# The last gate and up tile on 128 partitions, one down product earlier, h's first part and the first output group on other engines

## The chip, the cores and the metric

The kernel runs on all 8 cores of one Trainium2 chip, one launch. The metric is the device time of the slowest core in microseconds, as the median of several runs. A second number is the span of one profiled execution, from a core's first to its last instruction.

## The reference, cut to what matters

The input `x` is 2 x 512 x 1024; each core owns 128 of its 1024 tokens. The first layer normalizes a token, rounds it and the context (1024 x 1024 for each batch) to 8-bit integers, multiplies them and adds the product to `x`. The second layer is a quantized feed-forward block:

```python
x = x * jax.lax.rsqrt(jnp.mean(x * x, axis=-1, keepdims=True) + EPS) * rmsnorm_weight
q, s = _quant_act(x)            # per token: s = max|x| / 127, q = round(x / s)
Wgq, wsg = _quant_w(Wg)         # per row of Wg, Wu (2752 x 1024) and Wd (1024 x 2752)
gate = (q @ Wgq.T) * s * wsg.T
up   = (q @ Wuq.T) * s * wsu.T
h = silu(gate) * up             # 128 tokens x 2752 on a core
q2, s2 = _quant_act(h)
out = (q2 @ Wdq.T) * s2 * wsd.T # 128 x 1024, added to x
```

Every core reads all the weights and quantizes them itself, 33.8 MB in f32, beside its context of 4 MB.

## The kernel before

**Gate and up weights.** The 2752 rows of `Wg` and `Wu` come in 22 tiles. Tile i holds 128 rows of both, side by side in one partition: 2 x 1024 floats. The last one, tile 21, has only 64 rows left, so it lies on 64 partitions. A tile passes through five engines: SyncE loads it into one of 8 slots (`load_w`, L250); VectorE takes the two maxima of a row (`w_max`, L502) and their reciprocals (L509); GpSimd scales and rounds each half to int8 (`round_w`, L304); TensorE transposes pairs of int8 as f16 words (`turn_w`, L685) into one of three PSUM slots `tp`; ScalarE empties the slot to bf16 (`empty_w`, L354). Four tiles make a chunk of 512 columns; there are six chunks, the last with 192 columns (tiles 20 and 21). TensorE multiplies a chunk's gate half and its up half while the next chunk's tiles are turned (`project`, L757), and before each half spreads the row maxima over the partitions with f32 transposes (`fill_w_rows`, L716), which ScalarE reads (L374).

**From gate and up to h.** VectorE scales the gate product (`gate`, L519), ScalarE applies silu (L390), GpSimd multiplies by the up row scales (`weigh_silu`, L310), VectorE multiplies by the up product (`hidden`, L527) and takes h's maxima (L532). After the last maximum three small instructions (L613 to L615) make h's scale and release `h_coef`. ScalarE then rounds h to int8 in two parts, columns 0 to 1535 and 1536 to 2751 (L447), TensorE turns them (`turn_q2`), ScalarE empties them into `q2T`.

**Down weights.** `Wd` is loaded in 8 row tiles d(0) to d(7), 128 x 2752, d(7) in two halves (L269, L273). VectorE takes the maximum of a tile (`d_max`, L604) and its reciprocal (L609), GpSimd rounds it in two parts (`round_d`, L317), TensorE turns the parts, ScalarE empties them into `wdT` (L354), and `down(j)` (L774) multiplies: 22 matmuls for 128 output columns. A `down(j)` waits until ScalarE has emptied both parts of d(j); `down(6)` is such a one. For d(7) the work is split: VectorE rounds and empties the first part (L662, L667), GpSimd and ScalarE the second (L317, L464).

**Order.** Every engine runs its own list in the order written; semaphores tie them together. TensorE's list near the end is: turn d(0), d(1), both q2 parts, then for j = 2 to 6 turn d(j) followed by `DOWNS` products, so that `down(0)` follows d(2) and `down(4)`, `down(5)` both follow d(6); then the first part of d(7), the row scales of output columns 512 to 895, the second part of d(7), `down(6)`, the last row scales, `down(7)`. VectorE's list is: `w_max` 21, d_max(0), gate and hidden of chunks 4 and 3, d_max(1), gate(5), hidden(4), d_max(2), hidden(5), h's scale, d_max(3) to d_max(7), then d(7)'s work. GpSimd rounds d(0) to d(6) in order, then the second part of d(7).

**Output.** The columns leave in three groups: 0 to 511, 512 to 895, 896 to 1023. For the first, ScalarE copies the product out of PSUM with h's scale (L458), GpSimd multiplies by the row scales (L344) and adds `x` (L346). The other two are VectorE's (`finish`: L623 scales, L626 adds). SyncE stores each group (L276), in that order.

## Time and profile before

| | us |
|---|---|
| median of 3 runs (lowest, highest) | 141.42 (141.31, 143.28) |
| the profiled execution, time | 141.85 |
| its longest span, core 6 | 139.1 |
| its shortest span, core 2 | 136.8 |
| busy on the slowest core: DVE, ACT, POOL, PE | 103.2, 95.7, 89.1, 81.9 |
| DMA, mean over the span | 282 GB/s |

PE is TensorE, DVE VectorE, ACT ScalarE, POOL GpSimd, SP SyncE. Every core has its own zero of time, at its first instruction. A busy time is a sum over stages with different limits, so it doesn't say which engine a stage waits for; for that, one reads the chain of waits and the timeline of the stage. The time of the profiled execution is 2.75 us above its longest span.

### The profile page before, as it was taken

To read this page: it belongs to the slowest core of one execution; us is meant where nothing else is said; L and a number is where in the kernel's file an instruction comes from. 1 tells how busy PE (TensorE), PEld (TensorE's weight loads), DVE (VectorE), ACT (ScalarE), POOL (GpSimd) and SP (SyncE) were. 2 spreads that over 40 slices of the span, in tenths; PEclk is the share of its full clock that TensorE was granted. 3 is DMA by queue.
4 is the path that set the end of the run, shared out by engine and by line. 5 is a ranking of instruction groups with operands and counts; after the bars stand their busy time and mean duration, and the time that the engine had idled before them with its cause. 6 is when DMAs were issued, how large, how long until landed. Compare 5 with 4: busy or idle time off the path is not lost.

```text
span 139.0 us, 2221 instructions; the slowest of 8 cores (136.8 to 139.1 us)
## 1 busy us (share of the span) xinstructions
PE 81.9 (59%) x655; PEld 53.7 (39%) x655; DVE 103.2 (74%) x113; ACT 95.7 (69%) x86; POOL 89.1 (64%) x91
## 2 busy tenths in 40 slices
PE   0501861951015169835965974985994316998990
PEld 0400320330002054522633543553453215998980
DVE  0550070465899998998699999799598999999493
ACT  4059938255853633999299499599666799699960
POOL 4004639660029297759779959999909956888670
PEclk9999999599555556985698698697799755579999
DMA  3999999999999999999999999999999999810004
GB/s 108 224 309 297 337 342 321 339 344 288 372 330 344 280 346 332 318 356 323 335 335 328 318 349 248 196 395 402 283 310 329 333 333 328 310 76 5 0 2 151
DMA packets 5706, 39.19 MB, mean 282 GB/s; under 512 B 768, under 2 KB 1024, under 8 KB 1536
## 3 DMA queue, kind: packets, MB, share of 16 engines
q1 hardware_dynamic: 5552, 39.06, 86.8%
q8 instruction: 5, 0.08, 0.2%
q14 instruction: 5, 0.04, 0.1%
q10 hardware_dynamic: 144, 0.01, 0.1%
HBM read 38.54 MB, written 0.52 MB: 281 GB/s over the span
## 4 chain that ended last, share of the span: by engine, by line
DVE 33%; PE 19%; issue 17%; DMA 11%; POOL 10%; ACT 6%; SPq 1%; DVEq 1%; POOLq 0%; ACTq 0%
DVE w_amax L502 13%; DVE d_amax L604 11%; DMA w_slots<-w_gate_up 11%; PE gu L757 7%; POOL w_int L304 7%; PE tp L685 3%; ACT w_words L354 3%; PE y_acc L757 3%; DVE h_max L532 2%; PE gu L736 2%; PE y_acc L736 2%; POOL g_buf L310 2%; PE y_acc L774 2%; PE row_ps L716 2%; ACT g_buf L390 1%
## 5 line engine op out<-in xcount | busy, mean ns | idle before, releaser
L354 ACT ACTIVATE w_words<-tp 128x2048 bf16<-128x2048 int8 (+1 forms) x22 | 40.0, 1836 | 20.8 <-PE tp L685 20.8
L304 POOL TENSOR_SCALAR w_int<-w_slots,w_inv 128x1024 int8<-128x1024 f32 x24 | 26.5, 1118 | 17.7 <-DVE w_inv L509 16.2
L502 DVE TENSOR_REDUCE w_amax<-w_slots 128x2 f32<-128x2050 f32 x12 | 27.2, 2284 | 13.6 <-DMA w_slots<-w_gate_up 13.6
L685 PE MATMUL tp<-ident,w_int 128*128 128x128 f16 (+1 forms) x176 | 16.0, 236 | 17.9 <-POOL w_int L304 17.9
L317 POOL TENSOR_SCALAR w_slots<-w_words,d_inv 128x1216 int8<-128x1216 f32 (+1 forms) x15 | 21.6, 1453 | 5.4 <-DVE d_inv L609 5.4
L304 POOL TENSOR_SCALAR w_int<-wdT,w_inv 128x1024 int8<-128x1024 f32 (+1 forms) x20 | 22.0, 1116 | 4.6 <-DVE w_inv L509 4.2
L502 DVE TENSOR_REDUCE w_amax<-wdT 128x2 f32<-128x2050 f32 (+1 forms) x10 | 22.6, 2282 | 0.8 <-DMA wdT<-w_gate_up 0.8
L685 PEld LDWEIGHTS tp<-ident,w_int 128*128 128x128 f16 (+1 forms) x176 | 12.0, 105 | 24.3 <-issue 22.7
L604 DVE TENSOR_REDUCE d_amax<-w_words 128x1 f32<-128x2753 f32 x7 | 21.1, 3017 | 0.0
L354 ACT ACTIVATE wdT<-tp 128x1536 bf16<-128x1536 int8 (+2 forms) x15 | 19.1, 1330 | 2.4 <-PE tp L685 2.3
L757 PE MATMUL gu<-w_words,qT 128*128 128x512 bf16 x48 | 15.2, 474 | 0.9 <-ACT w_words L354 0.9
L296 POOL TENSOR_SCALAR wdT<-wdT 128x1024 bf16<-128x1024 uint8 x8 | 8.2, 1043 | 11.2 <-ACT wdT L368 11.1
L685 PE MATMUL tp<-ident,w_slots 128*128 128x128 f16 (+1 forms) x99 | 9.8, 253 | 8.2 <-POOL w_slots L317 4.5
L757 PE MATMUL y_acc<-w_words,qT 128*128 128x512 bf16 (+1 forms) x48 | 11.9, 401 | 2.3 <-ACT w_words L354 2.3
L368 ACT ACTIVATE wdT<-w_words,prm,cst 128x1024 uint8<-128x1024 f32 x8 | 9.7, 1233 | 4.5 <-DMA w_words<-ctx 4.5
L774 PE MATMUL y_acc<-wdT,q2T 128*128 128x128 bf16 (+1 forms) x154 | 11.4, 240 | 0.5 <-ACT q2T L354 0.5
L685 PEld LDWEIGHTS tp<-ident,w_slots 128*128 128x128 f16 (+1 forms) x99 | 7.9, 116 | 9.5 <-issue 9.5
L774 PEld LDWEIGHTS y_acc<-wdT,q2T 128*128 128x128 bf16 (+1 forms) x154 | 10.6, 109 | 0.7 <-issue 0.7
L310 POOL TENSOR_TENSOR g_buf<-g_buf,w_rows 128x512 f32<-128x512 f32 (+1 forms) x6 | 6.9, 1153 | 4.9 <-ACT g_buf L390 4.9
L374 ACT ACTIVATE w_rows<-row_ps 128x512 f32<-128x512 f32 (+3 forms) x15 | 8.1, 541 | 1.3 <-PE row_ps L716 1.3
L736 PE MATMUL gu<-wdT,ones 128*128 128x512 bf16 x16 | 6.6, 502 | 4.1 <-POOL wdT L296 4.1
L685 PE MATMUL tp<-ident,wdT 128*128 128x128 f16 x8 | 1.2, 299 | 13.1 <-ACT wdT L427 7.7
(99 smaller groups left out, 106.6 us busy)
## 6 DMA issues: line engine op xcount, KB each, us to landing
w_slots<-w_gate_up SPq DMA_DIRECT2D x12, 1024.0 KB, 13.3
w_words<-w_down SPq DMA_DIRECT2D x7, 1376.0 KB, 19.3
wdT<-w_gate_up SPq DMA_DIRECT2D x9, 1024.0 KB, 12.9
w_words<-ctx SPq DMA_DIRECT2D x4, 1024.0 KB, 13.9
w_words<-w_down SPq DMA_DIRECT2D x2, 688.0 KB, 18.4
x_t<-x SPq DMA_DIRECT2D x1, 512.0 KB, 3.6
wdT<-w_gate_up SPq DMA_DIRECT2D x1, 512.0 KB, 14.3
out<-yw SPq DMA_DIRECT2D x1, 256.0 KB, 2.1
```

What stands on the lines that cost most here:

```text
L296: pool.tensor_scalar(ctx_q[:, k, :], ctx_int[:, k % CI, :], -CENTRE, 1.0, ALU.add, ALU.mult)\
L304: pool.tensor_scalar(w_int[0:rows(i), i % WQ, n * D:(n + 1) * D], w_floats(i)[:, n * D:(n + 1) * D], w_inv[0:rows(i), i, n:n + 1], Q_MAX7, ...
L310: pool.tensor_tensor(g_buf[:, c % 2, 0:cols], g_buf[:, c % 2, 0:cols], w_rows[:, c % 2, 1, 0:cols], ALU.mult)\
L317: pool.tensor_scalar(d_int[:, j % 2, part_cols(g)], d_stage[j][:, part_cols(g)], d_inv[:, j:j + 1], Q_MAX7, ALU.mult, ALU.mult).then_inc(d ...
L354: nc.scalar.activation(dst, turned(n, blocks, width, dt), ACT.Copy, bias=bias).then_inc(tp_emptied, 1)
L368: nc.scalar.activation(ctx_int[:, k % CI, :], ctx_pair[k // 2][:, k % 2 * D:(k % 2 + 1) * D], ACT.Identity, bias=prm[:, 3:4], scale=cst[:, ...
L502: nc.vector.tensor_reduce(w_amax[0:rows(i), i, :], with_pads, AX_X, ALU.max, apply_absolute_value=True).then_inc(w_maxed, 1)
L604: nc.vector.tensor_reduce(d_amax[:, j:j + 1], d_padded[j], AX_X, ALU.max, apply_absolute_value=True).then_inc(d_clamped, 1)
L685: last = nc.tensor.transpose(tp[0:cols, n % TPS, b * P:b * P + part], words[:, at:at + cols], ident16[0:part, 0:part])
L736: last = nc.tensor.matmul(acc[:, half, :], lhs, ctx_q[:, k, half * BANK:(half + 1) * BANK], start=(k == 0), stop=(k == KS - 1))
L757: ins = nc.tensor.matmul(gate_up[c][:, n, 0:cols], qT[:, k, :], wT[c][:, n, k, :], start=(k == 0), stop=(k == KD - 1))
L774: last = nc.tensor.matmul(y, q2T[0:pair_rows(k), k, :], wdT[0:pair_rows(k), k, j * P:(j + 1) * P], start=(k == 0), stop=(k == 2 * IB - 1))
```

## The change

Tile 21 is laid out in its own tensor, 64 rows of `Wg` above 64 rows of `Wu`: 128 partitions of 1024 floats. So it has one maximum a partition, one rounding, four transposes; ScalarE empties its gate columns and its up columns in two copies, each half a transposed block wide. The row maxima of this tile are spread first, at a column shift, and tile 20's are written over what lies left of them. GpSimd rounds the first part of h, behind its wait for `h_coef` and ahead of d(2). `down(4)` follows the turning of d(5). The first output group is scaled by VectorE in one instruction straight from PSUM, between its rounding and its emptying of d(7); ScalarE's copy and GpSimd's multiplication go, GpSimd's addition stays.

The diff, without its unchanged lines:

```diff
@@ -57,17 +57,17 @@
-    assert D == 2 * BANK and SK == D and KD == KS and D % PAIR == 0 and I % 2 == 0
+    assert 2 * I_LAST == P and D == 2 * BANK and SK == D and KD == KS and D % PAIR == 0 and I % 2 == 0
...
-    wgu_d = nc.dram_tensor("w_gate_up", [I, 2, D], F32, kind="ExternalInput").ap()
+    wgu_d = nc.dram_tensor("w_gate_up", [(IT - 1) * P, 2, D], F32, kind="ExternalInput").ap()
+    w_end_d = nc.dram_tensor("w_gate_up_end", [2 * I_LAST, D], F32, kind="ExternalInput").ap()
...
-    def rows(i):
-        return P if i < IT - 1 else I_LAST
+    END = IT - 1
@@ -161,7 +161,7 @@
-            return w_slot[i % WS][0:rows(i), PAD:PAD + 2 * D]
+            return w_slot[i % WS][:, PAD:PAD + (2 * D if i < END else D)]
@@ -211,7 +211,7 @@
-        y_copied, first_scaled, first_made = sem("y_copied"), sem("first_scaled"), sem("first_made")
+        first_scaled, first_made = sem("first_scaled"), sem("first_made")
@@ -224,7 +224,7 @@
-        DOWNS = (1, 1, 1, 1, 2)
+        DOWNS = (1, 1, 1, 2, 1)
@@ -247,8 +247,8 @@
-                sp.dma_start(w_floats(i), wgu_d[i * P:i * P + rows(i), :, :].rearrange("i n d -> i (n d)"))\
-                    .then_inc(w_in[i % WS], 16)
+                src = wgu_d[i * P:(i + 1) * P, :, :].rearrange("i n d -> i (n d)") if i < END else w_end_d
+                sp.dma_start(w_floats(i), src).then_inc(w_in[i % WS], 16)
@@ -300,9 +300,9 @@
-                for n in range(2):
-                    pool.tensor_scalar(w_int[0:rows(i), i % WQ, n * D:(n + 1) * D], w_floats(i)[:, n * D:(n + 1) * D],
-                                       w_inv[0:rows(i), i, n:n + 1], Q_MAX7, ALU.mult, ALU.mult).then_inc(w_rounded, 1)
+                for n in range(2 if i < END else 1):
+                    pool.tensor_scalar(w_int[:, i % WQ, n * D:(n + 1) * D], w_floats(i)[:, n * D:(n + 1) * D],
+                                       w_inv[:, i, n:n + 1], Q_MAX7, ALU.mult, ALU.mult).then_inc(w_rounded, 1)
@@ -337,11 +337,12 @@
+                if j == 1:
+                    pool.wait_ge(h_coef, 1)
+                    pool.tensor_scalar(h_int[:, part_cols(0)], h[:, part_cols(0)], m2[:, 1:2], 1.0, ALU.mult, ALU.mult)\
+                        .then_inc(h_rounded[0], 1)
...
-            pool.wait_ge(y_copied, 1)
-            pool.wait_ge(row_read, row_no["d", 0] + 1)
-            pool.tensor_tensor(y_buf[:, first], y_buf[:, first], d_rows[:, first], ALU.mult).then_inc(first_scaled, 1)
@@ -355,7 +356,14 @@
-                empty(("w", i), wT_pairs[i // PER][:, :, :, i0:i0 + rows(i)], 2 * DB, rows(i))
+                if i < END:
+                    empty(("w", i), wT_pairs[i // PER][:, :, :, i0:i0 + P], 2 * DB)
+                    return
+                act.wait_ge(tp_filled, turn_no["w", i] + 1)
+                for n in range(2):
+                    half = turned(turn_no["w", i], DB)[:, :, :, n * I_LAST:(n + 1) * I_LAST]
+                    ins = nc.scalar.activation(wT_pairs[i // PER][:, n * DB:(n + 1) * DB, :, i0:i0 + I_LAST], half, ACT.Copy)
+                ins.then_inc(tp_emptied, 1)
@@ -443,9 +451,8 @@
-            for g in range(len(parts)):
-                nc.scalar.activation(h_int[:, part_cols(g)], h[:, part_cols(g)], ACT.Copy, scale=m2[:, 1:2])\
-                    .then_inc(h_rounded[g], 1)
+            nc.scalar.activation(h_int[:, part_cols(1)], h[:, part_cols(1)], ACT.Copy, scale=m2[:, 1:2])\
+                .then_inc(h_rounded[1], 1)
@@ -454,8 +461,6 @@
-            act.wait_ge(down_mm, PER)
-            nc.scalar.activation(y_buf[:, 0:PER * P], y_flat[:, 0:PER * P], ACT.Copy, scale=s2[:, 0:1]).then_inc(y_copied, 1)
@@ -498,15 +503,16 @@
-                with_pads = w_slot[i % WS][0:rows(i), PAD - 1:PAD - 1 + 2 * (D + 1)].rearrange("p (n d) -> p n d", n=2)
-                nc.vector.tensor_reduce(w_amax[0:rows(i), i, :], with_pads, AX_X, ALU.max,
+                halves = 2 if i < END else 1
+                with_pads = w_slot[i % WS][:, PAD - 1:PAD - 1 + halves * (D + 1)].rearrange("p (n d) -> p n d", n=halves)
+                nc.vector.tensor_reduce(w_amax[:, i, 0:halves], with_pads, AX_X, ALU.max,
...
-                part = slice(0, rows(i1 - 1))
-                nc.vector.reciprocal(w_inv[part, i0:i1, :], w_amax[part, i0:i1, :]).then_inc(w_coef, i1 - i0)
+                halves = 2 if i1 <= END else 1
+                nc.vector.reciprocal(w_inv[:, i0:i1, 0:halves], w_amax[:, i0:i1, 0:halves]).then_inc(w_coef, i1 - i0)
@@ -661,6 +667,10 @@
+            dve.wait_ge(down_mm, PER)
+            dve.wait_ge(row_read, row_no["d", 0] + 1)
+            nc.vector.scalar_tensor_tensor(out=y_buf[:, 0:PER * P], in0=y_flat[:, 0:PER * P], scalar=s2[:, 0:1],
+                                           in1=d_rows[:, 0:PER * P], op0=ALU.mult, op1=ALU.mult).then_inc(first_scaled, 1)
@@ -688,9 +698,9 @@
-                words = w_int[0:rows(i), i % WQ, :].bitcast(F16)
-                turn(("w", i), rows(i), (w_rounded, 2 * i + 1, words[:, 0:D // 2], D // 2),
-                     (w_rounded, 2 * i + 2, words[:, D // 2:D], D // 2))
+                words = w_int[:, i % WQ, :].bitcast(F16)
+                halves = range(2 if i < END else 1)
+                turn(("w", i), P, *((w_rounded, 2 * i + n + 1, words[:, n * D // 2:(n + 1) * D // 2], D // 2) for n in halves))
@@ -712,18 +722,19 @@
-                for b, (column, part) in enumerate(columns):
-                    last = nc.tensor.transpose(row_ps[:, b * P:b * P + part], column.to_broadcast([part, P]),
-                                               ident32[0:part, 0:part])
+                for at, column in columns:
+                    last = nc.tensor.transpose(row_ps[:, at:at + P], column.to_broadcast([P, P]), ident32[:, :])
...
-                fill_rows(("w", c, n), w_maxed, chunk_tiles(c)[-1] + 1,
-                          [(w_amax[0:rows(i), i, n:n + 1], rows(i)) for i in chunk_tiles(c)])
+                columns = [(i % PER * P, w_amax[:, i, n:n + 1]) for i in chunk_tiles(c) if i < END]
+                if END in chunk_tiles(c):
+                    columns.insert(0, (END % PER * P - n * I_LAST, w_amax[:, END, 0:1]))
+                fill_rows(("w", c, n), w_maxed, chunk_tiles(c)[-1] + 1, columns)
...
-                fill_rows(("d", n), d_clamped, j1, [(d_amax[:, j:j + 1], P) for j in range(j0, j1)])
+                fill_rows(("d", n), d_clamped, j1, [((j - j0) * P, d_amax[:, j:j + 1]) for j in range(j0, j1)])
@@ -840,7 +851,10 @@
-    w_gate_up = np.ascontiguousarray(np.stack([np.asarray(L0_ffn_Wg), np.asarray(L0_ffn_Wu)], axis=1))
+    Wg, Wu = np.asarray(L0_ffn_Wg), np.asarray(L0_ffn_Wu)
+    whole = I // P * P
+    w_gate_up = np.ascontiguousarray(np.stack([Wg[:whole], Wu[:whole]], axis=1))
+    w_gate_up_end = np.ascontiguousarray(np.concatenate([Wg[whole:], Wu[whole:]], axis=0))
@@ -848,6 +862,7 @@
-                        "params": params, "w_gate_up": w_gate_up, "w_down": w_down})
+                        "params": params, "w_gate_up": w_gate_up,
+                        "w_gate_up_end": w_gate_up_end, "w_down": w_down})
```

## Rows read from the trace of the kernel before

**Rows 1.** Spans and granted clocks of the cores, whole run.

```profile
core 3: 139.0 us, clock 0.803
...
core 6: 139.1 us, clock 0.802
```

**Rows 2.** Timeline of core 6, 94 to 107: start, length, engine, line, shapes, [idle before].

```profile
94.52 2.27 DVE L502 TENSOR_REDUCE w_amax<-wdT 64x2 f32<-64x2050 f32 x1
...
100.55 0.60 PE L685 MATMUL tp<-ident,w_int 64*128 64x64 f16 x8
...
100.93 0.69 DVE L519 TENSOR_TENSOR g_buf<-gu,w_rows 128x512 f32<-128x512 f32 x1 [0.58 <-PE gu L757]
...
106.37 0.75 DVE L527 SCALAR_TENSOR_TENSOR h<-gu,s_act,g_buf 128x512 f32<-128x512 f32 x1 [0.40 <-POOL g_buf L310]
```

**Rows 3.** Timeline of core 3, 105 to 107 us.

```profile
105.90 0.75 DVE L527 SCALAR_TENSOR_TENSOR h<-gu,s_act,g_buf 128x512 f32<-128x512 f32 x1
```

**Rows 4.** Timeline of core 6, 108 to 130 us, h's scaling to d's copies.

```profile
108.09 5.58 POOL L317 TENSOR_SCALAR w_slots<-w_words,d_inv 128x1536 int8<-128x1536 f32 x4
...
113.15 2.77 ACT L447 ACTIVATE w_slots<-h,m 128x1536 int8<-128x1536 f32 x2 [0.19 <-DVE m L615]
...
114.86 0.80 PE L685 MATMUL tp<-ident,w_slots 128*128 128x128 f16 x6 [3.39 <-ACT w_slots L447]
...
115.83 2.56 ACT L354 ACTIVATE q2T<-tp 128x1536 bf16<-128x1536 int8 x2
...
116.57 2.80 POOL L317 TENSOR_SCALAR w_slots<-w_words,d_inv 128x1536 int8<-128x1536 f32 x2 [2.90 <-DVE d_inv L609]
...
118.74 2.50 PE L774 MATMUL y_acc<-wdT,q2T 128*128 128x128 bf16 x22 [0.54 <-ACT q2T L354]
...
119.86 2.80 POOL L317 TENSOR_SCALAR w_slots<-w_words,d_inv 128x1536 int8<-128x1536 f32 x2 [0.49 <-DVE d_inv L609]
...
121.95 7.53 ACT L354 ACTIVATE wdT<-tp 128x1536 bf16<-128x1536 int8 x6 [1.10 <-PE tp L685]
```

**Rows 5.** Groups by line and shape, core 6, from 88 us: busy, mean ns.

```profile
L317 POOL TENSOR_SCALAR w_slots<-w_words,d_inv 128x1536 int8<-128x1536 f32 x7 | 10.8, 1545 | 5.4 <-DVE d_inv L609 5.4
...
L374 ACT ACTIVATE w_rows<-row_ps 128x512 f32<-128x512 f32 x4 | 2.4, 610 | 0.0
```

**Rows 6.** Timeline of core 6, 129 us to the end.

```profile
129.67 2.62 PE L774 MATMUL y_acc<-wdT,q2T 128*128 128x128 bf16 x44
...
130.02 1.04 DVE L662 TENSOR_SCALAR w_slots<-w_words,d_inv 128x1536 int8<-128x1536 f32 x1 [0.18 <-DVE d_inv L609]
...
130.07 2.05 POOL L317 TENSOR_SCALAR w_slots<-w_words,d_inv 128x1216 int8<-128x1216 f32 x1 [0.82 <-DVE d_inv L609]
...
132.13 0.50 PE L685 MATMUL tp<-ident,w_slots 128*128 128x128 f16 x6
...
132.73 1.76 DVE L667 CAST wdT<-tp 128x1536 bf16<-128x1536 int8 x1 [1.68 <-PE tp L685]
...
133.07 1.39 PE L774 MATMUL y_acc<-wdT,q2T 128*128 128x128 bf16 x22
...
135.37 0.95 DVE L626 TENSOR_TENSOR yw<-yw,x_t 128x384 f32<-128x384 f32 x1
```

**Rows 7.** Timeline of core 3, 129 us to the end.

```profile
129.70 2.62 ACT L354 ACTIVATE wdT<-tp 128x1536 bf16<-128x1536 int8 x2
...
132.62 1.40 PE L774 MATMUL y_acc<-wdT,q2T 128*128 128x128 bf16 x22
...
134.91 1.29 DVE L626 TENSOR_TENSOR yw<-yw,x_t 128x384 f32<-128x384 f32 x1
...
136.12 0.34 DVE L623 SCALAR_TENSOR_TENSOR yw<-gu,s,w_rows 128x128 f32<-128x128 f32 x1
```

**Rows 8.** Timeline of core 0, the add of output columns 512 to 895.

```profile
133.70 0.56 DVE L626 TENSOR_TENSOR yw<-yw,x_t 128x384 f32<-128x384 f32 x1
```

**Rows 9.** Busy time by engine, granted clock, DMA share, GB/s; core 3.

```profile
122.00:124.00 2.00, 2.00 (x28) 2.00 (x26) 1.89 (x3) 2.00 (x2) 1.50 (x2) 0.68 0.25 105
```

## The prediction

> **What bounds the kernel now.** I read the cores first. The eight spans lie within 2.3 us, cores 3 and 6 are the longest [rows 1], so a gain counts only as far as both have it. Then the chain of waits back from the last instruction, and the timeline beside it. Up to about 122 us the DMA engines are full; in core 3 their share then falls to 0.25 [rows 9], before VectorE takes the maxima of d(7) near 125.8. So the last 30 us are no longer set by loads. There the chain runs through VectorE's row maxima of the down weights, one after the other: GpSimd gets a new tile every 3.29 us (119.86 less 116.57) and sits idle 0.49 us before each [rows 4]. After the last maximum the chain turns through GpSimd, TensorE, VectorE's emptying of d(7) and the last two products [rows 6].
>
> Two more limits lie close behind. ScalarE makes six copies in 7.53 us from 121.95 with no pause [rows 4]. In core 3 it ends d(6)'s copies at 129.70 + 2.62 = 132.32, and `down(6)`, which waits for them, starts at 132.62 [rows 7]. After an earlier ScalarE copy TensorE needed 0.35 us to start (115.83 + 2.56 = 118.39 to 118.74) [rows 4]. By that, `down(6)` in core 3 could not have started earlier, whatever TensorE did before it. This decides my sum.
>
> **The end tile.** VectorE's maximum of tile 21 takes 2.27 us for 2050 elements [rows 2]. With 1025 it lies between half, 1.1, and no gain; I take half, as this long reduction's time goes with its length. But the instruction after d_max(0), gate(4), already waits 0.58 us for TensorE's chunk 4 [rows 2], and that product depends on tiles up to 19 and on the turning of tile 20, none of which moves. The 1.1 us turn into a longer wait there. On GpSimd two roundings become one, about 1.1 us less, equally covered: tile 21 is turned only after that product. TensorE's eight transposes of 0.60 us [rows 2] become four: 0.3 us off the path to `weigh_silu(4)` and hidden(4). ScalarE's two copies of 512 elements cost 2 x 0.61 [rows 5] against one of 1024, which must lie between 0.61 and 1.22: at most 0.6 more, likely 0.2, and they start 0.3 earlier; uncovered, they take back the 0.3. The wider f32 transposes add at most two times 0.1. Hidden(4) waited 0.40 for GpSimd in core 6 [rows 2], while core 3 shows no wait worth a mark there [rows 3]. So VectorE's whole later chain comes 0.3 us earlier in core 6 (bounds 0 and 0.4) and 0.1 in core 3 (0 to 0.2). The load moves the same 512 KB in twice as many rows, behind it the queue is long: nothing, with 0.2 as the bound.
>
> **h's first part on GpSimd.** ScalarE did both parts in 2.77 us from 113.15, and TensorE turned the first at 114.86 [rows 4]. GpSimd needs 1.545 for such a form [rows 5], as much as ScalarE did, so the turning starts at the same time within 0.1. It is over at 115.66, ScalarE's copy began at 115.83: parallel work gains at most 0.2, and the copies' 2.56 us stay. I take 0. The price stands in GpSimd's queue: d(1) and d(2) took 5.58 us from 108.09, ending at 113.67, followed by an idle 2.90 [rows 4]. Now d(2) waits for h's scale and for h: GpSimd is at 114.7 after h, at 117.5 after d(2), 0.9 late for d(3), whose second part is done at 120.3. TensorE takes d(3) only after `down(0)`, 118.74 + 2.50 = 121.24 [rows 4]. Hidden. The delay shrinks by 0.49 a tile, so d(5) is on time. Without this cover it would cost up to 0.9.
>
> **down(4) moved up.** The two products take from 129.67 to 132.13, 1.23 us each [rows 6]. With one of them ahead of d(6), where TensorE waits for GpSimd anyway, the turning of d(7) could start 1.23 earlier. Its words are ready when VectorE's rounding ends, 130.02 + 1.04 = 131.06 [rows 6]: 0.95 earlier. GpSimd's second part ends at 130.07 + 2.05 = 132.12 [rows 6]; its turning (before at 132.79, 0.28 ahead of `down(6)`) could start at 132.25, so `down(6)` at 132.53 instead of 133.07: 0.54, and 0.3 more by VectorE's earlier chain, 0.84 in all. ScalarE allows less. In core 6 its six copies end at 129.48 [rows 4], the row read adds 0.5 and d(6)'s two copies 2.6 of core 3's kind [rows 7]: 132.45 with what overlaps. Less 0.3, plus 0.35, `down(6)` starts at 132.5: gain 0.6. In core 3, by the same limit, only the 0.1 is left. Bounds: 0.1 and 0.84.
>
> **The first output group.** ScalarE's copy and GpSimd's multiplication (about 0.8 and 1.3) lie beside the path. VectorE takes over with one instruction over 512 columns from PSUM; its like took 0.75 [rows 2]. It goes between 131.06 and 132.73, where VectorE is idle 1.68 [rows 6]. With the turning some 0.9 earlier it ends at 131.85, about when d(7)'s words come. At most 0.1 is exposed, and that not to `down(7)`, 1.57 behind `down(6)`. What it waits for, `down(3)` and the first row scales, is long there. GpSimd's addition now falls near 132 instead of over VectorE's. That addition of columns 512 to 895 took 1.29 in core 3, 0.95 in core 6 [rows 6, 7], 0.56 in core 0 [rows 8]. In core 3 `down(7)` ends at 132.62 + 1.57 + 1.40 = 135.59, yet the last scaling starts at 136.12 [rows 7]; with the usual 0.17 it would at 135.76. Gain 0.36; in core 6 under 0.1, as there the product is as late as VectorE. The Trainium skill (SBUF — State Buffer, Who interferes with whom) says that a VectorE instruction with two SBUF inputs is blocked for the whole of a GpSimd instruction that reads SBUF. By that rule core 3's addition simply stood until GpSimd was done and the whole difference to core 0 goes, as in my sum; if the two only shared the port, part of it could stay.
>
> **Sum.** Core 6: 0.6 + 0.05, to 138.45. Core 3: 0.1 + 0.36, to 138.55. The longest span falls from 139.1 to 138.55, by 0.55. The profiled execution of 141.85 would be 141.3; it lies 0.4 above the median of 141.42, from which I get 140.87, said as 140.9. By the bounds the gain lies between 0 (nothing early, all covers just missed) and 1.2 (0.84 + 0.36), 141.4 to 140.2.
>
> **Rivals.** First, *no change*. VectorE's new scaling could hold up GpSimd's last rounding, as L662 does: that rounding took 2.05 beside it [rows 6], while two parts take 2.80 elsewhere [rows 4]. For 0.75 more, `down(6)` starts at 132.9 in core 6 and at about 132.7 in core 3; what is left is 0.2, giving 141.2. Against it: the new instruction reads its first input from PSUM and isn't L662's kind. The same time comes out where the emptying's two copies take the transposes' gain. By the Trainium skill's rule above (one SBUF input, no two-port mode) this blocking would not happen at all. Chance 0.15, 141.2 to 141.6.
>
> Second, *the end tile's 1.1 us get through*. VectorE's maxima near the end have no pause, so what it is early before gate(4) counts in full if TensorE's chunk 4 isn't the wait. For: the wait is only 0.58 [rows 2], and differs between cores. Against: it is a wait, and its product doesn't start earlier. It gives 0.55 + 1.1, 139.8. Chance 0.11.
>
> Third, *slower: TensorE at half clock for longer*. It stands idle 3.39 us before h's turning [rows 4], and its clock is then at the low level: `down(0)` takes 2.50 at 1.2 GHz against 1.39 for a product at 2.4 [rows 4, 6]. Core 3's mean of 0.68 from 122 to 124 [rows 9] shows the rise within that stretch. GpSimd's detour leaves more of a hole between h's turning and that of d(2). If the rise comes one product later, that product costs 1.1 more and d's turning 0.5 (0.80 for six against 0.50) [rows 4, 6], and ScalarE's unbroken copies start that much later: 1.6 less 0.55 is 1.05 slower, 142.5. It decides once the rise falls behind the next product's start. The skill (TensorE: Matmul & The Clock Gate, What's actually happening) has the rate follow how busy TensorE has been recently; by it holes alone could do this. Against it: the work from `down(0)` on is unbroken as before, and the hole closes before it. Chance 0.08.
>
> My forecast, 140.4 to 141.2, has 0.62; 0.04 is left for loads that fall otherwise, half to each side of 2%. The range takes forecast and no change and most of the second rival: 139.9 to 141.7, with some 0.16 outside. Over 2% (2.8 us, about what this kernel's measurement can tell from no change) lies hardly anything: faster 0.03, same 0.94, slower 0.03.
>
> **What would show it.** Tile 21's maximum near 1.2 us, with gate(4)'s wait longer by about 1.1, not VectorE's chain; hidden(4) 0.1 to 0.3 earlier, with it all maxima. GpSimd's h part of 1.5 us and d(3) late by 0.9, d(5) not. The first turning of d(7) about 0.9 earlier, VectorE's scaling of 0.75 in front of its emptying, `down(6)` right behind ScalarE's d(6) copies. VectorE's addition of 384 columns at 0.56. I am wrong if `down(6)` starts well before ScalarE's copies plus 0.3, if VectorE's chain moves by a microsecond, or if the clock's rise moves by a product.

## The result, and the profile after

The changed kernel takes 140.04 us (median of 20 runs, 138.68 to 141.70) against 141.62 for the kernel before in the same comparison (20 runs, 140.59 to 143.28). The ratio is 0.9875, with 0.985 to 0.9901 as its interval: 1.77 us faster (0.0125 of 141.6), between 1.4 and 2.1. My median of 140.9 stood for a gain of 0.55. The direction is right and the time lies in the range, but the gain is more than twice the forecast, above even the 1.2 that the bounds allowed: two terms of the sum were missing, and a third was too small. The profiled execution below took 141.70, the longest of the twenty; its longest span is 139.1, in core 4.

The first half of the changed kernel's trace reads as forecast. Timeline of core 6 after the change, VectorE and GpSimd:

```profile
91.77 1.21 DVE L508 TENSOR_REDUCE w_amax<-wdT 128x1 f32<-128x1025 f32 x1
...
99.96 0.69 DVE L525 TENSOR_TENSOR g_buf<-gu,w_rows 128x512 f32<-128x512 f32 x1 [3.41 <-PE gu L768]
...
104.92 0.74 DVE L533 SCALAR_TENSOR_TENSOR h<-gu,s_act,g_buf 128x512 f32<-128x512 f32 x1
...
111.75 1.54 POOL L342 TENSOR_SCALAR w_slots<-h,m 128x1536 int8<-128x1536 f32 x1 [2.42 <-DVE m L621]
113.39 11.12 POOL L317 TENSOR_SCALAR w_slots<-w_words,d_inv 128x1536 int8<-128x1536 f32 x8
```

Tile 21's maximum takes 1.21 us where [rows 2] had 2.27, and gate(4) waits 3.41 where it waited 0.58. That is more than the 1.1 saved, as in this run VectorE's maximum of tile 20 had no wait for its load either (in core 6 of before it had one of 2.74). In the mean of the eight cores gate(4) starts at 99.69 before and at 99.63 after. One execution can't settle by this whether anything got through, as the same mean lies anywhere between 98.1 and 99.7 in the kernels below, which differ little up to there; the layout alone settles it, below. Hidden(4), 5.44 behind gate(4) in [rows 2], is now 4.96 behind it, and no wait is marked on it. In core 3, where none was marked before either [rows 3], it moves from 5.19 to 4.96. GpSimd takes h's part in 1.54 and then runs without a gap where it had 0.49 before each tile [rows 4].

The second half holds what I missed. Timeline of core 3 after the change, from VectorE's rounding of d(7) to the end (span 137.3):

```profile
128.64 1.04 DVE L668 TENSOR_SCALAR w_slots<-w_words,d_inv 128x1536 int8<-128x1536 f32 x1 [0.17 <-DVE d_inv L615]
128.69 2.05 POOL L317 TENSOR_SCALAR w_slots<-w_words,d_inv 128x1216 int8<-128x1216 f32 x1 [0.82 <-DVE d_inv L615]
...
128.90 2.63 ACT L355 ACTIVATE wdT<-tp 128x1536 bf16<-128x1536 int8 x2
129.61 0.74 DVE L672 SCALAR_TENSOR_TENSOR yw<-y_acc,s,w_rows 128x512 f32<-128x512 f32 x1
...
130.72 1.26 POOL L347 TENSOR_TENSOR yw<-yw,x_t 128x512 f32<-128x512 f32 x1
130.73 1.76 DVE L677 CAST wdT<-tp 128x1536 bf16<-128x1536 int8 x1 [0.39 <-PE tp L695]
...
131.67 1.39 PE L785 MATMUL y_acc<-wdT,q2T 128*128 128x128 bf16 x22 [0.34 <-ACT wdT L355]
...
132.05 3.71 SPq L276 DMA_DIRECT2D out<-yw  x3
...
133.01 1.39 PE L785 MATMUL gu<-wdT,q2T 128*128 128x128 bf16 x22
...
133.96 0.56 DVE L632 TENSOR_TENSOR yw<-yw,x_t 128x384 f32<-128x384 f32 x1
134.58 0.35 DVE L629 SCALAR_TENSOR_TENSOR yw<-gu,s,w_rows 128x128 f32<-128x128 f32 x1
135.03 0.29 DVE L632 TENSOR_TENSOR yw<-yw,x_t 128x128 f32<-128x128 f32 x1
```

And the same stretch of core 3 before the change, its lines that do not stand in [rows 7] (span 139.0):

```profile
132.28 1.76 DVE L667 CAST wdT<-tp 128x1536 bf16<-128x1536 int8 x1 [1.68 <-PE tp L685]
...
134.18 1.39 PE L774 MATMUL gu<-wdT,q2T 128*128 128x128 bf16 x22
...
134.51 1.27 POOL L346 TENSOR_TENSOR yw<-yw,x_t 128x512 f32<-128x512 f32 x1
...
135.85 1.43 SPq L276 DMA_DIRECT2D out<-yw  x3
...
136.56 0.29 DVE L626 TENSOR_TENSOR yw<-yw,x_t 128x128 f32<-128x128 f32 x1
```

Core 7 of the kernel before, VectorE's rounding of d(7), ScalarE's copies of d(6) and `down(6)`:

```profile
127.91 2.63 ACT L354 ACTIVATE wdT<-tp 128x1536 bf16<-128x1536 int8 x2
128.79 1.04 DVE L662 TENSOR_SCALAR w_slots<-w_words,d_inv 128x1536 int8<-128x1536 f32 x1 [0.18 <-DVE d_inv L609]
131.85 1.40 PE L774 MATMUL y_acc<-wdT,q2T 128*128 128x128 bf16 x22
```

Take `down(6)` first. After, it starts 3.03 us behind VectorE's rounding, and 0.14 behind the end of ScalarE's copies (128.90 + 2.63 = 131.53) in seven of the eight cores: ScalarE is its limit. Before, it starts 3.05 to 3.07 behind the rounding in all eight cores, while ScalarE's copies end anywhere from 0.30 us ahead of it (core 3) to 1.31 (core 7, 127.91 + 2.63 = 130.54): there TensorE's own list was the limit, the two products and both turnings one behind the other, and ScalarE stood close behind it. Measured from the rounding, the moved product brings `down(6)` only 0.03 in core 3 and 0.01 in core 6.

But `down(7)` follows `down(6)` by 1.34 after and by 1.56 before (134.18 less 132.62 of [rows 7]). Before, VectorE's cast of d(7) ended at 132.28 + 1.76 = 134.04, just ahead of `down(7)`: that product waited for it, though no wait is marked on it. The distance from the cast's end to `down(7)` is 0.14 or 0.15 in all eight cores before, and 0.3 to 0.5 after. VectorE's addition takes 0.56 instead of 1.29. And the three stores of SyncE, which before all went out from 135.85 on, now begin at 132.05. From VectorE's last end to the end of the span it is 139.0 less 136.85, 2.15, before, and 137.3 less 135.32, 1.98, after.

I cut each core's trace at gate(4) and at VectorE's last end. The stretch between (called the tail) is 36.12 us before and 35.28 after in the median core (after, seven of the eight lie within 0.02); what follows it (called the end) is 2.34 and 2.05 in the mean of the eight cores. A second measure is each kernel's span averaged over the eight cores and all its runs: 137.22 before (83 runs) and 136.00 after (32 runs), each within about 0.1. The ratios leave out disturbed executions, 16 of these 32 and 17 of those 83, while the medians and this mean keep them, and as that selection is uneven I compare small effects by the mean over all; without them the mean spans are 137.21 and 135.68, 1.53 apart. The mean's difference, 1.22, is about what tail and end give, 0.84 + 0.3; of the 1.53, 0.4 would be left over.

### The profile page after: what moved, and what is told of

Same layout as the page of the kernel before. It is cut to its first block, busy times and chain, and to the rows that moved or that the text cites. A ratio compares the mean times of both kernels' runs of the same rounds, so it can differ in the third digit from the quotient of the medians.

```text
span 139.1 us, 2205 instructions; the slowest of 8 cores (133.7 to 139.1 us)
## 1 busy us (share of the span) xinstructions
PE 81.5 (59%) x645; PEld 54.5 (39%) x651; DVE 102.0 (73%) x114; ACT 93.9 (68%) x85; POOL 88.3 (64%) x90
## 2 busy tenths in 40 slices
DMA packets 5770, 39.19 MB, mean 282 GB/s; under 512 B 768, under 2 KB 1024, under 8 KB 1664
## 4 chain that ended last, share of the span: by engine, by line
PE 24%; DVE 24%; issue 19%; DMA 13%; ACT 9%; POOL 6%; SPq 1%; DVEq 1%; POOLq 0%; ACTq 0%
DVE w_amax L508 15%; DMA w_words<-ctx 13%; PE gu L768 6%; PE y_acc L785 5%; PE tp L695 4%; ACT w_words L355 3%; POOL w_int L304 2%; PE y_acc L768 2%; PE y_acc L747 2%; DVE d_amax L610 2%; PE gu L747 2%; POOL w_slots L317 2%; ACT wdT L355 2%; DVE h_max L538 2%; PE row_ps L726 2%
## 5 line engine op out<-in xcount | busy, mean ns | idle before, releaser
L355 ACT ACTIVATE w_words<-tp 128x2048 bf16<-128x2048 int8 x21 | 39.0, 1874 | 19.5 <-PE tp L695 19.5
L695 PE MATMUL tp<-ident,w_int 128*128 128x128 f16 x172 | 16.1, 239 | 18.1 <-POOL w_int L304 18.1
L304 POOL TENSOR_SCALAR w_int<-wdT,w_inv 128x1024 int8<-128x1024 f32 x19 | 21.0, 1120 | 4.9 <-DVE w_inv L515 3.2
L695 PEld LDWEIGHTS tp<-ident,w_int 128*128 128x128 f16 x172 | 12.2, 106 | 24.3 <-issue 22.5
L508 DVE TENSOR_REDUCE w_amax<-wdT 128x2 f32<-128x2050 f32 (+1 forms) x10 | 21.5, 2175 | 0.0
L768 PE MATMUL gu<-w_words,qT 128*128 128x512 bf16 x45 | 14.2, 470 | 2.0 <-ACT w_words L355 1.8
L768 PE MATMUL y_acc<-w_words,qT 128*128 128x512 bf16 (+1 forms) x46 | 11.1, 391 | 3.0 <-ACT w_words L355 2.7
L747 PE MATMUL gu<-wdT,ones 128*128 128x512 bf16 x15 | 7.2, 574 | 3.9 <-POOL wdT L296 3.9
L768 PEld LDWEIGHTS gu<-w_words,qT 128*128 128x128 bf16 x48 | 5.5, 117 | 8.5 <-issue 6.1
```

The source lines that it names most:

```text
L304: pool.tensor_scalar(w_int[:, i % WQ, n * D:(n + 1) * D], w_floats(i)[:, n * D:(n + 1) * D], w_inv[:, i, n:n + 1], Q_MAX7, ALU.mult, ALU.m ...
L355: nc.scalar.activation(dst, turned(n, blocks, width, dt), ACT.Copy, bias=bias).then_inc(tp_emptied, 1)
L508: nc.vector.tensor_reduce(w_amax[:, i, 0:halves], with_pads, AX_X, ALU.max, apply_absolute_value=True).then_inc(w_maxed, 1)
L695: last = nc.tensor.transpose(tp[0:cols, n % TPS, b * P:b * P + part], words[:, at:at + cols], ident16[0:part, 0:part])
L747: last = nc.tensor.matmul(acc[:, half, :], lhs, ctx_q[:, k, half * BANK:(half + 1) * BANK], start=(k == 0), stop=(k == KS - 1))
L768: ins = nc.tensor.matmul(gate_up[c][:, n, 0:cols], qT[:, k, :], wT[c][:, n, k, :], start=(k == 0), stop=(k == KD - 1))
```

## The experiments

**First question: which part brought it, and was it the load?** After the result my theory L was that the end tile's load was the hidden gain: on 64 partitions it had slowed the DMA engines. Its rival T was that the last stretch brought it. Four kernels, all built from the two above.

*The layout alone*: the change without the lines below.

```diff
-        DOWNS = (1, 1, 1, 1, 2)
+        DOWNS = (1, 1, 1, 2, 1)
...
+                if j == 1:
+                    pool.tensor_scalar(h_int[:, part_cols(0)], ...)
...
+            nc.vector.scalar_tensor_tensor(out=y_buf[:, 0:PER * P], ...)
```

> The kernel before with the new layout of tile 21 alone (load, maximum, rounding, transposes, two copies); the product's place, h and the first group as before. Theory L (the old load of 64 partitions x 8 KB held up the DMA engines, the new one of 128 x 4 KB doesn't): the stretch before gate(4) shrinks, VectorE's wait for tile 20 goes, the span falls by 1.0 to 1.5 us (ratio 0.990 to 0.993), most of the whole change's 1.77. Theory T (the gain lies in the three edits near the end): at most 0.3 us (ratio above 0.997). My sum of the prediction: 0.1 to 0.3 us.

Measured: 141.41 us, ratio 0.9972 (0.9942 to 1.0002). Tail 36.00, end 2.47, mean span 137.19. VectorE in core 3:

```profile
90.77 1.21 DVE L510 TENSOR_REDUCE w_amax<-wdT 128x1 f32<-128x1025 f32 x1
...
98.93 0.69 DVE L527 TENSOR_TENSOR g_buf<-gu,w_rows 128x512 f32<-128x512 f32 x1 [3.40 <-PE gu L766]
```

*The three others alone*: exactly those lines on the old layout.

> The kernel before with the three other edits (down(4) moved up, h's first part on GpSimd, first output group on VectorE), tile 21 in its old layout. Theory L: only what the tail gives, 0.4 to 0.6 us (ratio 0.996 to 0.997), VectorE still waits for tile 20 in most cores. Theory T: 1.4 us or more (ratio 0.990 or less).

Measured: 140.86 us, ratio 0.9911 (0.9874 to 0.9949), between what T and L had said and much nearer to T. Tail 35.40, end 1.98, mean span 136.20. VectorE in core 3:

```profile
92.23 2.27 DVE L500 TENSOR_REDUCE w_amax<-wdT 64x2 f32<-64x2050 f32 x1
...
100.35 0.69 DVE L517 TENSOR_TENSOR g_buf<-gu,w_rows 128x512 f32<-128x512 f32 x1 [2.29 <-PE gu L759]
```

With the short tile gate(4) waits 3.40, with the long one 2.29: the 1.1 us turn into wait, one for one, and the mean span of the layout alone is the kernel before's (137.19 against 137.22). Only core 0 of the kernel before shows no wait at gate(4), so that there a part of the 1.1 could have got through. The layout is worth 0.12 of tail, the three others 0.72; together the 0.84 of the whole.

*The load alone*: the same 512 KB as 128 rows of 4 KB. The work on the tile stays on 64 partitions, so half of its columns hold what the slot held before, and the last 64 columns of h are not the reference's; shapes and instructions are those of the kernel before.

```diff
+                sp.dma_start(w_slot[(IT - 1) % WS][:, PAD:PAD + D], w_end_d)
```

> The kernel before, but tile 21 is loaded as 128 partitions x 4 KB (the same 512 KB); every instruction on it is as before, on 64 partitions, so half of its columns hold what the slot held, and the last 64 columns of h are not those of the reference. This takes the load's shape apart from the work on the tile. Theory L: 0.9 to 1.3 us faster (ratio 0.991 to 0.994), DMA rate between 84 and 92 us above 300 GB/s instead of some 240. Rival C (the gain is VectorE's, GpSimd's and TensorE's shorter work on tile 21): no change, ratio 1.000 within 0.002.

*The load over all partitions, twice as large*: 128 rows of 8 KB, the lower ones zeros.

```diff
-                sp.dma_start(w_floats(i), wgu_d[i * P:i * P + rows(i), :, :]...)
+                sp.dma_start(w_slot[i % WS][:, PAD:PAD + 2 * D], wgu_d[i * P:(i + 1) * P, :, :]...)
```

> The kernel before, but tile 21's load is padded with zero rows to a whole tile: 128 partitions x 8 KB, 1024 KB instead of 512; the work on it stays on 64 partitions. If the load's partition span sets its cost (theory L), twice the bytes cost nothing: ratio 0.995 to 1.002, and the rate between 84 and 92 us stays above 300 GB/s. If bytes alone count, 512 KB more at some 330 GB/s put every later load 1.6 us back: ratio 1.004 to 1.011.

Measured: 141.75 us (ratio 0.9983, 0.9946 to 1.0021) and 141.64 (1.0008, 0.9972 to 1.0043); mean spans 137.41 and 137.24. Windows of core 3; the last two columns are the DMA engines' busy share and GB/s. The kernel before:

```profile
84.00:88.00 4.00, 2.50 (x15) 1.77 (x16) 3.90 (x4) 4.00 (x4) 4.00 (x4) 0.72 1.06 240
88.00:92.00 4.00, 4.00 (x25) 2.19 (x24) 2.09 (x2) 2.38 (x3) 4.00 (x5) 0.86 0.99 243
92.00:96.00 4.00, 2.15 (x25) 1.44 (x24) 3.76 (x5) 3.75 (x5) 3.96 (x6) 1.00 1.01 416
```

The load alone:

```profile
84.00:88.00 4.00, 3.93 (x16) 2.23 (x17) 3.90 (x4) 3.12 (x3) 4.00 (x4) 0.58 1.02 340
88.00:92.00 4.00, 3.62 (x36) 2.48 (x35) 3.75 (x5) 3.01 (x3) 4.00 (x6) 1.00 0.99 322
92.00:96.00 4.00, 2.18 (x17) 1.49 (x16) 3.89 (x3) 4.00 (x4) 3.96 (x4) 0.77 0.98 322
```

At the same full share the engines move 240 GB/s while the 64-row load is among the transfers, and 340 without it; from 84 to 88 us it is 198 to 267 in the eight cores against 323 to 356. L's first half holds so far. But the next stretch runs at 416 against 322: over the 16 us from 84 on it is 303 against 325, so about half of the loss is made up for by then. The Trainium skill (SBUF — State Buffer, Door 1: The DMA port swizzle) has partitions 0 to 63 reach only half of SBUF's ports; the rates here agree. And what is left of it is covered: the mean spans with the reshaped load are 137.41, 137.24 and, with the whole layout, 137.19, against 137.22. Where VectorE does wait for tile 20, as in core 3 of the kernel before (1.91), gate(4)'s wait is shorter by as much: 1.91 + 0.33 against the 2.29 above. L fell as a cause.

**Second question: which of the three others, and is it the tail or the end?** Each undone alone in the changed kernel, so a part's worth is read from the whole (changed kernel: tail 35.28, end 2.05, mean span 136.00).

*The products back*: `DOWNS = (1, 1, 1, 1, 2)`.

> The changed kernel with down(4) back behind the turning of d(6). My theory now: the moved product frees not down(6), which waits for ScalarE's copies of d(6), but VectorE's emptying of d(7), on which down(7) waited before. So the emptying starts 0.6 us later after VectorE's rounding of d(7) (2.7 instead of 2.1), down(7) falls 1.6 us behind down(6) again instead of 1.34, and the tail from gate(4) to VectorE's last instruction grows by 0.2 to 0.3 us from 35.28; the last store still lands 2.0 us after it. Rival (the prediction's terms: down(6) gains by the move): tail longer by 0.6 or more, by a later down(6).

Measured: 140.52 us, ratio 0.9914 (0.9859 to 0.9969). Tail 35.54, end 2.02, mean span 136.42. Core 3:

```profile
129.12 1.76 DVE L677 CAST wdT<-tp 128x1536 bf16<-128x1536 int8 x1 [1.02 <-PE tp L695]
129.46 1.39 PE L785 MATMUL y_acc<-wdT,q2T 128*128 128x128 bf16 x22
...
131.03 1.39 PE L785 MATMUL gu<-wdT,q2T 128*128 128x128 bf16 x22
```

The cast is late again and `down(7)` is 1.57 behind `down(6)` again, right at its end (129.12 + 1.76 = 130.88). `down(6)` is 3.06 behind VectorE's rounding again, 0.03 later. Together this is 0.26, and nearly all of it is the term I left out.

*h's first part back on ScalarE*: ScalarE's loop over both parts again.

> The changed kernel with both parts of h back on ScalarE. My theory: the first part is as quick on either engine, ScalarE then stands idle until it is turned; q2T's copies end within 0.2 us of the same place, tail 35.2 to 35.4. Rival P (the parallel rounding is what makes the tail shorter): 0.4 us longer or more. Rival G (GpSimd's detour costs): tail shorter than 35.1.

Measured: 140.53 us, ratio 0.9918 (0.9875 to 0.9961). Tail 35.28, end 2.05, mean span 136.23. The tail of the median core is that of the changed kernel to 0.01: where h is rounded makes no difference there. The mean span is 0.23 longer, with 0.14 as the standard error of that difference, so a small cost is neither shown nor excluded.

*The first group back* on ScalarE and GpSimd:

```diff
+            nc.scalar.activation(y_buf[:, 0:PER * P], y_flat[:, 0:PER * P], ACT.Copy, ...)
+            pool.tensor_tensor(y_buf[:, first], y_buf[:, first], d_rows[:, first], ALU.mult)
-            nc.vector.scalar_tensor_tensor(out=y_buf[:, 0:PER * P], ...)
```

> The changed kernel with the first output group back on ScalarE's copy and GpSimd's two instructions. My theory: this group is the main part of the gain. GpSimd's addition falls on VectorE's addition of columns 512 to 895, which becomes 1.0 to 1.3 us instead of 0.56, so the tail is 0.4 to 0.8 us longer; and the group's store goes out 3 to 4 us later, just ahead of the last two, so the span ends 2.2 to 3.0 us after VectorE's last instruction instead of 2.0. Together 0.7 to 1.2 us in the mean span of the cores. Rival (the prediction's terms): at most 0.4 us, and nothing behind VectorE's last instruction.

Measured: 141.24 us, ratio 0.9973 (0.9924 to 1.0022). Tail 36.00, end 2.45, mean span 136.98: this part alone is worth 1.0 by the mean spans. Core 3:

```profile
130.41 1.26 POOL L350 TENSOR_TENSOR yw<-yw,x_t 128x512 f32<-128x512 f32 x1
130.64 1.44 DVE L637 TENSOR_TENSOR yw<-yw,x_t 128x384 f32<-128x384 f32 x1
131.74 1.60 SPq L276 DMA_DIRECT2D out<-yw  x3
132.01 0.34 DVE L634 SCALAR_TENSOR_TENSOR yw<-gu,s,w_rows 128x128 f32<-128x128 f32 x1
```

VectorE's addition starts while GpSimd's runs and ends 0.41 behind it (132.08 against 131.67); the kernel before shows 0.42 (134.91 + 1.29 against 134.51 + 1.27). An addition that takes 0.56 alone was held by GpSimd's: wherever the two overlap in this kernel, the kernel before and the layout alone, it ends 0.41 to 0.44 behind GpSimd's, whether it took 0.95 or 1.44. The parts of the tail (0.12, 0.26 and 0.72) add up to more than its 0.84, because with the old group it is GpSimd's addition that sets the end: the layout alone, with the late `down(7)`, and this kernel, with the early one, both have a tail of 36.00.

*The first store late*: all as changed, but SyncE holds the 256 KB store until the second group is ready.

```diff
             for n, (j0, j1) in enumerate(d_groups):
-                sp.wait_ge(*((y_made, n) if n else (first_made, 1)))
+                if n == 0:
+                    sp.wait_ge(first_made, 1)
+                sp.wait_ge(y_made, max(n, 1))
```

> The changed kernel, but SyncE holds the first group's store back until the second group is made, as it came out before; nothing else is changed. If the three stores in a row are what stretches the end, the span ends 2.2 to 3.0 us after VectorE's last instruction instead of 1.95 to 2.26, 0.3 us more in the mean of the cores, with the tail up to there at 35.28 as it was. If the stores don't hinder each other: no change.

Measured: 140.79 us, ratio 0.9968 (0.9925 to 1.001). Tail 35.26, unchanged; end 2.68, mean span 136.82. Core 3 (span 137.4), timeline and then its DMA issues (the last number is us from issue to landing):

```profile
134.06 1.31 SPq L278 DMA_DIRECT2D out<-yw  x3
134.49 0.29 DVE L634 TENSOR_TENSOR yw<-yw,x_t 128x128 f32<-128x128 f32 x1
```

```profile
out<-yw SPq DMA_DIRECT2D x1, 64.0 KB, 1.9
```

The same row of the changed kernel, core 3:

```profile
out<-yw SPq DMA_DIRECT2D x1, 64.0 KB, 1.5
```

The last issue is over 0.59 behind VectorE's end (0.44 in the changed kernel), and the 64 KB take 1.9 us to land against 1.5. In the eight cores they take 1.7 to 2.0, against 1.5 or 1.6 in six cores of the changed kernel (1.9 in the other two). So the time of the *first* store counts though its data waits for no one: issued with the others it costs the end 0.6, 0.15 of it in core 3 by SyncE's later last issue and 0.4 by the landing. The kernel before, with its three stores in a row, did a part of this.

**Third question: is the long wait at gate(4) worth anything?** The layout leaves VectorE idle 3.4 us there, as much as a maximum of the down weights takes. Four kernels run together, the changed one again among them.

*The changed kernel again.*

> The changed kernel itself, once more, beside the next three and with the spans of all cores of the kernel before on the same chip. The tail (from gate(4) to VectorE's last instruction) is 0.85 us shorter and the stretch behind it 0.3 to 0.4, so the mean span of the cores should be 1.15 to 1.3 us below the kernel before's. If it is 1.6 or more, something ahead of gate(4) belongs to the change that the profiles compared so far don't show.

Measured: 140.73 us, mean span 136.13 against 137.41 of the 17 runs of before beside it: 1.28 less, as expected. The ratio, 0.9833 (0.9766 to 0.9901), rests on three of the twelve runs and says little more than that.

*Row scales early*: the first row scales read ahead of d(3), and `down(4)` put between d(6)'s two turnings.

```diff
-                if j == LAST - 2:
+                if j == Q2_AFTER + 1:
                     act.wait_ge(h_made, NCH - 1)
                     read_rows(("d", 0), d_rows[:, 0:PER * P])
...
+            fill_d_rows(0)
             for j in range(Q2_AFTER + 1, LAST):
-                turn_d(j)
...
+                turn_d_part(j, 0)
+                if j == LAST - 1:
+                    down(LAST - 3)
+                turn_d_part(j, 1)
+                down(j - 2 if j < LAST - 1 else LAST - 2)
```

> The changed kernel with ScalarE relieved near the end: the first row scales are spread right behind the turning of h and read by ScalarE behind d(2)'s copies, where it waits 1.1 us, instead of ahead of d(6)'s copies; down(4) stands between the two turnings of d(6). Theory: down(6) and with it the end wait for ScalarE's unbroken copies, so 0.35 us of them gone shortens the tail by 0.3 (35.28 to about 34.95), until GpSimd's last rounding is the wait. Rival: another engine sets down(6) and the tail stays at 35.28.

Measured: 139.14 us, ratio 0.9767 (0.9703 to 0.9831). Tail 34.78, mean span 135.19. ScalarE's copies now end 1.0 to 1.1 ahead of `down(6)`, where it was 0.14, so its limit is gone, and the next one, GpSimd's last rounding, shows in core 5:

```profile
131.97 0.44 PE L694 MATMUL tp<-ident,w_slots 128*128 128x128 f16 x5 [0.22 <-POOL w_slots L316]
132.25 1.39 PE L784 MATMUL y_acc<-wdT,q2T 128*128 128x128 bf16 x22
```

That the relief of ScalarE brought the 0.5 is not shown, though. The edit also moved the rise of TensorE's clock: `down(1)`, the second product, takes 1.39 or 1.40 (the 2.4 GHz level) in all eight cores here. In seven of the eight of the changed kernel it takes about 2.2, between that and the 2.50 of `down(0)` at 1.2 GHz, so the rise falls within it. Core 3 of the changed kernel's repeat has the early rise without this edit:

```profile
120.82 1.39 PE L785 MATMUL y_acc<-wdT,q2T 128*128 128x128 bf16 x22
```

Its tail is 34.79, the same as here. So the early rise alone is enough for this gain. The mean span falls by 0.9, of which the tail gives 0.5; the rest was not followed.

*Maxima early*: VectorE takes d(1)'s maximum inside gate(4)'s wait and d(2)'s ahead of gate(5); GpSimd rounds d(0) and d(1) before it weighs the last two chunks.

```diff
             d_max(0)
             d_invert(0, 1)
+            d_max(1)
+            d_invert(1, 2)
             gate(NCH - 2)
             hidden(NCH - 3)
-            d_max(1)
-            d_invert(1, 2)
-            gate(NCH - 1)
-            hidden(NCH - 2)
             d_max(2)
             d_invert(2, 3)
+            gate(NCH - 1)
+            hidden(NCH - 2)
             hidden(NCH - 1)
```

> The changed kernel, but VectorE takes d(1)'s maximum ahead of gate(4), in the 3.3 us that it waits there for TensorE, d(2)'s ahead of gate(5), and hidden(5) right behind hidden(4); GpSimd rounds d(0) and d(1) ahead of the two silu products. Theory: VectorE's maxima up to d(7) are one unbroken chain, so all 3.3 us of one of them count as far as the loads are there; d(7) lands near 119, VectorE gets to it at 124.8. h's scale and everything behind come 2.2 us earlier, mean span 2 us below the changed kernel's, ratio to before 0.972 to 0.978. Rival (loads): the maxima then wait for loads and at most 0.5 us is left. Rival (ScalarE): its copies of d(0) and d(1) end no earlier, and 1.0 to 1.3 us is left.

Measured: 137.23 us, ratio 0.9696 (0.9656 to 0.9735): the best of all, 3% below the kernel before. Tail 32.38, mean span 134.23. VectorE in core 3:

```profile
96.51 3.02 DVE L610 TENSOR_REDUCE d_amax<-w_words 128x1 f32<-128x2753 f32 x1
...
100.32 0.69 DVE L525 TENSOR_TENSOR g_buf<-gu,w_rows 128x512 f32<-128x512 f32 x1 [0.52 <-issue]
...
102.03 3.02 DVE L610 TENSOR_REDUCE d_amax<-w_words 128x1 f32<-128x2753 f32 x1 [0.37 <-DMA w_words<-w_down]
...
109.78 0.17 DVE L621 RECIPROCAL m<-s 128x1 f32<-128x1 f32 x1
```

The whole maximum lies where gate(4) stood idle, and of the wait 0.52 is left. The tail is 2.9 us shorter, the mean span 1.9 (134.23 against 136.13): gate(4) itself starts 12.47 behind VectorE's maximum of tile 20 where the changed kernel had 12.05 (core 3), so 0.4 is given back ahead of the tail; what else the 1.0 between the two consists of was not followed. Nor were the edit's parts (the two maxima, hidden(5)'s place, GpSimd's roundings) taken apart. D(2)'s maximum now waits 0.37 for its load.

*Both.*

> Both of the last two together. If ScalarE's copies are the wait ahead of down(6) in either order, the gains add: 0.3 us below the kernel with early maxima alone, ratio to before 0.970 to 0.977.

Measured: 138.07 us, ratio 0.9757 (0.9711 to 0.9803). Tail 32.31, mean span 134.12, which is 0.1 from the one edit alone, while the median is 0.8 longer; six runs each can't tell the two apart. The gain of 0.3 that I expected on top did not come: the tail is 0.07 shorter.

## Why the prediction was right or wrong

**The end tile: right on the wait, too small on what comes behind it.** The maximum takes 1.21 us for 1025 elements, and gate(4)'s wait swallows what it saves. The second rival, that the 1.1 get through, fell. The load's shape was put at nothing with 0.2 as the bound; that holds for the time, though the transfers run faster for some 8 us. TensorE's shorter turning was put at 0.1 in core 3 and 0.3 in core 6; hidden(4) came 0.23 and 0.48 earlier, and VectorE's rounding of d(7) 0.25 and 0.50. I had taken core 3's unmarked hidden(4) for one that hardly waits. In the layout alone the same 0.25 reaches `down(6)` (31.67 behind gate(4) instead of 31.91 in core 3), but GpSimd's addition lets only 0.12 through to the end.

**h on GpSimd: right at 0 in the typical core.** The third rival was a later rise of TensorE's clock, and my own sign of being wrong was that it moves by a product. In core 6 it did. `down(1)` of core 6, before and after:

```profile
121.97 1.39 PE L774 MATMUL y_acc<-wdT,q2T 128*128 128x128 bf16 x22
```

```profile
120.74 2.25 PE L785 MATMUL y_acc<-wdT,q2T 128*128 128x128 bf16 x22
```

But GpSimd's detour is not shown as its cause: the slow `down(1)` stands in six cores of the kernel before, in seven of the changed one, in all eight of the layout alone and in six with h back on ScalarE, the last two without the detour. What decides between the cores stays open. Nor is the price the 1.6 that I gave it. In the changed kernel and its repeat the two cores with a fast `down(1)` have a tail of 34.97 and 34.79, the others 35.25 to 35.30 and one 35.58: 0.3 to 0.5, as GpSimd's last rounding is the next limit.

**Down(4) moved up: the step that failed.** I had `down(6)` gain 0.6 in core 6 and 0.1 in core 3, and put `down(7)` at "1.57 behind `down(6)`", as TensorE's own pace. Behind gate(4), `down(6)` did come 0.51 earlier in core 6 (32.14 to 31.63) and 0.28 in core 3 (31.91 to 31.63). But that is VectorE's earlier chain, 0.50 and 0.25; the moved product gave 0.01 and 0.03. So core 6's 0.6 came out nearly right by luck. That ScalarE's copies bound `down(6)` is true of the changed kernel; before, TensorE's list did, and ScalarE left 0.16 of room in core 3, since a product can start 0.14 behind a copy, where I had read 0.35 from another pair. The missing term is `down(7)`. Its 1.57 was VectorE's cast, which ended 0.14 ahead of it; without that wait the distance is 1.34. The early turning of d(7), which I priced at nothing in core 3, paid there: 0.22, and 0.26 with products back. Where `down(1)` is fast the move is worth more: core 7 with products back has such a one and a tail of 35.54 all the same, against 34.79 in the core of the repeat that has one.

**The first group: one term right, one missing.** The addition's fall from 1.29 to 0.56 is as said, and so is VectorE's 0.74 in front of the cast. GpSimd's last rounding took 2.05 as before with VectorE's new scaling beside it, and the first rival fell. The two additions, where they overlapped, ended a fixed 0.41 to 0.44 apart. By the Trainium skill (SBUF — State Buffer, Who interferes with whom) an instruction with at most one SBUF input leaves GpSimd alone, and one with two contends with a GpSimd instruction that reads SBUF, for which the pair of ports is locked for the whole instruction; both agree. What I left out is everything behind VectorE's last instruction. The mean end is 2.34 to 2.54 in the five kernels on the old group (the kernel before has the 2.34) and 1.98 to 2.05 in those on the new one that don't hold a store back: the large store gone early is worth 0.3 to 0.5. That its time is what counts was shown by holding back that one store.

**The sum.** From gate(4) on I had 0.46 in core 3 and 0.65 in core 6; measured were 0.86 and 0.76, plus 0.3 for the end. Core 3's 0.86 is 0.25 by VectorE's chain, 0.03 by `down(6)`, 0.22 by `down(7)` and 0.36 by the addition, this last to the hundredth what I had. Core 6's 0.76 is 0.50, 0.01, 0.23 and 0.02. So the time was missed by three terms: `down(7)` and the end, both put at nothing, and VectorE's chain, put too low. The mean span falls by 1.22, and these terms account for it. The comparison gives 1.77 (at least 1.4). The mean time of all executions falls by 1.42 (141.69 to 140.27): beside the mean span, the slowest core stands 1.93 off the mean before and 1.89 after, and 2.54 and 2.38 us lie outside the spans. What the 1.77 has beyond that, 0.35, is no more than half the width of its interval, and whether it belongs to the change stays open.

## What to carry to other kernels

A product that follows another at a regular distance may still wait for something: compare the distance with that of the same pair elsewhere, and list every operand's producer with its end before calling it the engine's pace. Here both `down(7)` and hidden(4) waited without a mark. The same holds for a limit: one core showed ScalarE's copies close ahead of `down(6)`, and all eight showed that they were not what it waited for. Count what comes behind the last compute instruction too: a large store that could have gone early lengthens the last small one. And a saving that turns into a wait is an offer: move work of the same size into the wait. The kernel with the early maxima did so, with GpSimd's roundings moved along, and its mean span fell by 1.9 us where the whole change had brought 1.2.

## What the hardware showed that I had not expected

A store of 64 KB took 1.7 to 2.0 us to land right behind 256 and 192 KB, and 1.5 or 1.6 in most cores where the 256 KB had gone two microseconds earlier; with the later issue this lengthened the end by 0.6 us in the mean of eight cores. With a load of 512 KB on 64 rows among them the DMA engines were fully busy at 240 GB/s for 8 us, where they moved 322 to 340 with the same bytes on 128 rows; the 4 us behind it ran at 416 and made up for about half. And where TensorE's clock rises, one product earlier or later, differs from core to core within one execution of one kernel, and moved the end of a core by 0.3 to 0.5 us.
